# Expert weights of a mixture-of-experts tail: loaded per tile from DRAM instead of copied from a resident set

## The chip, the cores and the metric

One core of a Trainium2 chip runs the whole program. The metric is the device time of one execution in microseconds (us); the program prepares its arrays once on the host and launches once.

## What is computed

A graph network layer and a feed-forward layer with node selection (part 1, part 2), then a second graph layer and a mixture of experts (part 3). The change touches part 3's experts alone. Of the reference, that is:

```python
def _L1_ffn_ref(x, Wg, bg, bias, W1, b1, W2, b2):      # x: 6250 nodes x 256, 8 experts, 2 per node
    gate_logits = x_flat @ Wg + bg + bias
    topk_vals, topk_idx = jax.lax.top_k(gate_logits, TOP_K)
    topk_w = jax.nn.softmax(topk_vals, axis=-1)
    combine = (jax.nn.one_hot(topk_idx, NUM_EXPERTS, dtype=x.dtype) * topk_w[..., None]).sum(axis=1)
    h = jax.nn.relu(jnp.einsum('td,edh->teh', x_flat, W1) + b1)
    y = jnp.einsum('teh,ehd->ted', h, W2) + b2
    out = jnp.einsum('ted,te->td', y, combine)
...
x = x + _L1_ffn_ref(_layernorm(x, axis=-1)[None], ...)[0]
```

W1 is 8 x 256 x 512 and W2 is 8 x 512 x 256, all float32: 512 KB per expert and matrix, 8 MB together. All matmuls are float32.

## The kernel before

Nodes are handled in 49 blocks of 128 (BLOCKS). Parts 1 and 2 write a normalised copy of the nodes. Between part 2 and part 3 stands a short stage of 7 batches of 7 blocks (BATCHES, MB): SP (SyncE) loads a batch from `base_d` (line 521), VectorE adds to it, SP writes it out (line 524), VectorE normalises it, and SP writes seven blocks of `table1` (line 527). Two buffers (`bbuf`) alternate: the load of batch t waits on `m_out[t % 2]`, that is until everything batch t - 2 wrote has landed. In this stage, at t == 1, SP also issues the two loads that bring **all** expert weights into SBUF (`ew1_sb`, `ew2_sb`, 4 MB each, lines 532 and 533), on the same queue.

Part 3 is a software pipeline, `all_steps1`, in which step i does three things in eight slices e = 0 to 7: the edge sums of block i (one-hot tiles made by VectorE, lines 1290 and 1293; TensorE builds and applies them, lines 1910 and 1926), the node work of block i - 1 (gates, normalisation, slots in a sorted list of rows), and from step 6 on two **expert tiles** ("a pair"), j = 2 * pair and 2 * pair + 1. An expert tile is 128 rows of `sorted_d` that belong to one expert. VectorE writes the list of tiles (`tile_i`: the expert in row 0, the first row in row 1). The 88 tiles of pairs 0 to 43 run inside the steps (IN_LOOP = 88), the other 18 (88 to 105) after the last step, in an end phase that has nothing else to do.

Per tile j, with buffer q = j % 2, the work is:

- SP, `load_tile`: reads the tile's first row from `tile_i` into a register, waits `r_tr` (tile j - 2 transposed) and `r_w2` (tile j - 2's gate read), and loads 128 x 265 numbers `tok[q]` (line 482).
- TensorE: `turn_tokens` transposes them (line 1700), ScalarE copies that to `tokT[q]` (1665); `tile_hidden` multiplies by `wt1[q]` (1969, 16 matmul instructions); ScalarE applies bias and relu (1673); `tile_output` multiplies by `wt2[q]` (1977, 8 instructions).
- VectorE: `first_weights` copies the expert's W1 from `ew1_sb` to `wt1[q]` (line 1371, 128 x 1024) and its bias (1372). `second_weights` waits for the tile's tokens and for the addition of tile j - 2 to have landed, copies gate and node numbers (1381, 1382) and W2 to `wt2[q]` (1383, 128 x 1024). `take_result` multiplies by the gate (1390).
- GpSimd: `add_result` adds the result to `out` with an indirect DMA (659), each only after the one before has landed.

In the end phase the orders are: TensorE `end_tile(j)`: turn j, hidden j - 1, output j - 2. VectorE: first weights j, result j - 2, second weights j. SP: `load_tile` 88, 89, then a wait until GpSimd's eight rows of padding (line 675) are in `sorted_d`, then 90 to 105. The padding is computed by `fill_rows`, which needs one small matmul (2022) that TensorE issues behind turn 88, turn 89 and hidden 88.

In the rows, PE is TensorE, DVE VectorE, ACT ScalarE, POOL GpSimd and SP SyncE; a "q" behind a name (SPq) is that engine's issue of DMAs. `w_sb` and `onehot` are the names under which the tile buffers live (`wt1[0]`, `wt2[0]`, `tok`, `tokT`, `res` in `w1_sb`/`w2_sb`; `wt1[1]`, `wt2[1]` in `onehot`), `arena` is the resident set.

Of the kernel before, what the change touches and what calls it, by code (L numbers as in the profile page):

```python
# [8 lines left out]
I32 = mybir.dt.int32  # L9
# [58 lines left out]
def gnn_kernel(nc, x, edge_ints, dst_lanes, src_lanes, norm0, norm1_lanes, wrel, wr, br, w1, b1, w2, b2,  # L68
# [9 lines left out]
    with ctx:  # L78
# [14 lines left out]
        ew1_sb = arena[:, 0:EXPERTS * KD * EHID].rearrange("p (e k n) -> p e k n", e=EXPERTS, k=KD)  # L93
        ew2_sb = arena[:, EXPERTS * KD * EHID:].rearrange("p (e c n) -> p e c n", e=EXPERTS, c=EC)
# [153 lines left out]
        def stage3_w2(n):  # L248
# [49 lines left out]
        s_ew = sem("s_expert_weights_in")  # L298
# [21 lines left out]
        g1 = {n: sem(f"g1_{n}") for n in ("in", "idx", "rows", "lanes", "rel", "oh", "sum", "add", "done")}  # L320
# [18 lines left out]
        r_tr, r_tT, r_w1, r_w2, r_hid, r_relu, r_y, r_res = (  # L339
            sem(f"r_{n}") for n in ("transposed", "tokensT", "first_weights", "second_weights", "hidden", "relu",  # L340
                                    "result", "taken"))
        r_add, r_blank, r_blank_list, r_lost = (
# [63 lines left out]
        def _(sp):  # L406
# [68 lines left out]
            row_sp = sp.alloc_register("tile_row_sp")  # L475

            def load_tile(j, q):
# [39 lines left out]
            for t in range(BATCHES + 1):  # L517
# [168 lines left out]
        def _(dve):  # L686
# [630 lines left out]
            def general_sums():  # L1317
# [3 lines left out]
                with dve.Fori(0, GROUPS) as g:  # L1321
                    tiles = bass.ds(TG * g, TG)
                    dve.tensor_copy(idx[:, 0, :], lane_dst.bitcast(I32)[:, tiles]).then_inc(g1["idx"], 1)
                    dve.tensor_copy(ewt[:, 0, :], lane_w[:, tiles]).then_inc(g1["lanes"], 1)
                    with dve.Fori(0, WINDOWS) as w:
# [4 lines left out]
                        dve.wait_ge(g1["lanes"], g + 1)  # L1330
# [60 lines left out]

            def tile_work(node, pair, e):
# [3 lines left out]
                if pair is not None:  # L1396
                    for q in range(2):
                        if e == 2 + q:
                            first_weights(2 * pair + q, q)
                        if e == 3 + q:  # L1400
                            second_weights(2 * pair + q, q, pair)
# [96 lines left out]
            def end_tile(j, q, times):  # L1498
                first_weights(j, q)
                take_result(j - 2, q, END_BANKS)  # L1500
                second_weights(j, q, times)
# [26 lines left out]
            for q in range(2):  # L1528
                first_weights(IN_LOOP + q, q)
                if q == 0:  # L1530
                    fill_rows()
            for q in range(2):
                second_weights(IN_LOOP + q, q, IN_LOOP // 2)
# [9 lines left out]
        def _(act):  # L1543
# [123 lines left out]
            def tile_relu(j, q, banks):  # L1667
                act.wait_ge(r_hid, j + 1)
                act.wait_ge(r_w1, j + 1)
# [24 lines left out]
        def _(pe):  # L1694
# [269 lines left out]
            def tile_hidden(j, q, bank):  # L1964
# [145 lines left out]
```

## Time and profile before

| what | value |
|---|---|
| median of 3 runs | 5944.17 us (5941.24 to 5996.15) |
| the profiled execution's own time | 5949.7 us |
| its span, first to last instruction | 5947.6 us |
| mean granted TensorE clock | 0.914 of full speed |
| parts 1 and 2 | 0 to about 3155 us |
| selection and the 7 batches | about 3155 to 3335 us |
| part 3, the 49 + 1 steps | about 3335 to 5785 us |
| the end phase, tiles 88 to 105 | about 5785 to 5947.6 us |

In a row of a timeline the first number is the start, the second the time from there to the end, and the bracket holds the idle time of that engine before the row and what ended it. A row may hold several instructions of the same kind (xN). A granted clock of 1.00 in a windows row is TensorE's upper level (2.4 GHz), 0.50 the lower one (1.2 GHz). "To landing" is the time from a DMA's issue until its data has arrived.

### The profile page before, as it was taken

How to read it: one execution, taken by the hardware profiler on the slowest of the kernel's cores; microseconds unless marked ns; L12 is line 12 of the kernel's file. 1: busy time of each engine (PE TensorE's matmuls, PEld its weight loads, DVE VectorE, ACT ScalarE, POOL GpSimd, SP SyncE). 2: the span in 40 equal slices, each digit the busy share in tenths (PEclk: the TensorE clock that was granted, in tenths of full speed). 3: DMA queues.
4: the chain of work that ended last, by engine and by line, in shares of the span. 5: the costliest groups of instructions: out<-in, count | busy, mean ns of one | idle time of the engine just before them, and what ended most of it. 6: DMA issues, size and time to landing. Idle time of an engine off the chain costs nothing. (4 is left out here: it accounts for less than half of the span.)

```text
span 5947.6 us, 108159 instructions
## 1 busy us (share of the span) xinstructions
PE 5176.9 (87%) x35472; PEld 4524.0 (76%) x35472; DVE 3763.1 (63%) x11836; ACT 1135.9 (19%) x2448; POOL 1936.5 (33%) x1847
## 2 busy tenths in 40 slices
PE   6888886999999999998993599999999999999975
PEld 2333336888888888888882589999999999999975
DVE  3222225676666666677664787777777777777772
ACT  1111110111111111111110122222222222222221
POOL 0000006777777777777760000111111111111012
PEclk9999997899888888899985799999999999999987
DMA  3333324333333333333333300111111111110112
GB/s 144 135 127 128 134 121 118 105 107 105 106 106 101 101 99 100 104 103 107 107 94 109 106 15 23 24 24 24 24 24 24 24 23 22 24 24 22 23 28 37
DMA packets 241903, 442.75 MB, mean 74 GB/s; under 512 B 81224, under 2 KB 177232, under 8 KB 235056
## 3 DMA queue, kind: packets, MB, share of 16 engines
q0 software_dynamic: 97968, 240.34, 15.4%
q1 hardware_dynamic: 122704, 86.00, 5.1%
q10 hardware_dynamic: 21168, 115.61, 4.9%
q8 instruction: 34, 0.56, 0.0%
q14 instruction: 29, 0.24, 0.0%
HBM read 279.88 MB, written 156.86 MB: 73 GB/s over the span
## 5 line engine op out<-in xcount | busy, mean ns | idle before, releaser
L600 POOL DMA_INDIRECT ring<-table,idx x1617 | 1657.6, 1025 | 1390.5 <-DVE idx L816 911.8
L1926 PE MATMUL ps_y<-ring,acc 128*128 128x128 f32 x9604 | 1236.6, 282 | 6.6 <-ACT ring L1619 6.6
L1926 PEld LDWEIGHTS ps_y<-ring,acc 128*128 128x128 f32 x9604 | 1177.7, 199 | 17.3 <-ACT ring L1619 14.8
L1748 PE MATMUL ps_seg<-onehot,ring 128*128 128x64 f32 x6468 | 878.4, 304 | 54.3 <-DMA ring<-table,idx 54.3
L1748 PEld LDWEIGHTS ps_seg<-onehot,ring 128*128 128x128 f32 x6468 | 874.9, 221 | 57.3 <-DMA ring<-table,idx 38.2
L1910 PE MATMUL ps_seg<-ring 128*128 128x128 f32 x4998 | 689.3, 281 | 239.1 <-DVE ring L1293 234.9
L1910 PEld LDWEIGHTS ps_seg<-ring 128*128 128x128 f32 x4998 | 625.8, 195 | 259.9 <-DVE ring L1293 150.3
L659 POOL DMA_INDIRECT out_x<-w_sb x106 | 168.7, 1592 | 1798.2 <-DVE w_sb L1390 1575.5
L1293 DVE TENSOR_SCALAR ring<-iota_w,pair,pair_w 128x128 f32<-128x128 f32 x2499 | 698.5, 341 | 0.0
L1619 ACT ACTIVATE ring<-ps_seg 128x512 f32<-128x512 f32 (+1 forms) x686 | 384.0, 560 | 1247.7 <-PE ps_seg L1910 1246.1
L1715 PE MATMUL ps_seg<-arena,hT 128*128 128x512 f32 x1176 | 540.6, 611 | 0.0
L1290 DVE TENSOR_TENSOR ring<-iota_w,pair 128x512 f32<-128x512 f32 (+1 forms) x686 | 440.1, 642 | 138.2 <-PE ps_seg L1910 117.7
L1787 PEld LDWEIGHTS ps_y<-arena 128*128 128x128 f32 x3528 | 429.6, 196 | 110.7 <-DVE arena L942 96.8
L1787 PE MATMUL ps_y<-arena 128*128 128x102 f32 x3528 | 440.3, 280 | 73.5 <-DVE arena L942 73.5
L768 DVE COPY arena<-ps_seg 128x512 f32<-128x512 f32 x196 | 135.4, 691 | 532.9 <-PE ps_seg L1715 532.9
L1715 PEld LDWEIGHTS ps_seg<-arena,hT 128*128 128x128 f32 x1176 | 228.3, 198 | 270.9 <-issue 270.6
L832 DVE TENSOR_SCALAR onehot<-iota_w,drel,ewt 128x64 f32<-128x64 f32 x1617 | 377.3, 334 | 13.5
L651 POOL DMA_INDIRECT sorted_d<-h,slot_i x98 | 96.0, 979 | 751.5 <-DVE slot_i L1258 736.6
L1592 ACT ACT_TABLE_LOAD x48 | 61.6, 1283 | 1320.4 <-DVE mv L876 1320.4
L1771 PE MATMUL ps_seg<-arena,ones_bf 128*128 128x459 bf16 (+8 forms) x1764 | 233.7, 279 | 52.7 <-DVE arena L928 41.3
L942 DVE TENSOR_TENSOR arena<-iota_w,arena 128x1152 f32<-128x1152 f32 x196 | 266.3, 1359 | 7.9
L1771 PEld LDWEIGHTS ps_seg<-arena,ones_bf 128*128 128x128 bf16 x1764 | 166.6, 103 | 127.4 <-DVE arena L928 50.8
(310 smaller groups left out, 5721.0 us busy)
## 6 DMA issues: line engine op xcount, KB each, us to landing
table<-arena ACTq DMA_DIRECT2D x49, 2048.0 KB, 6.6
ring<-table,idx POOLq DMA_INDIRECT x1617
w_sb<-sorted_d SPq DMA_DIRECT2D x106, 132.5 KB, 2.1
arena<-in_ew SPq DMA_DIRECT2D x2, 4096.0 KB, 19.8
xa<-in_x SPq DMA_DIRECT2D x49, 128.0 KB, 5.2
xb<-in_x SPq DMA_DIRECT2D x49, 128.0 KB
base_d<-base ACTq DMA_DIRECT2D x49, 128.0 KB
w_sb<-base_d SPq DMA_DIRECT2D x7, 896.0 KB, 6.0
```

The lines of the kernel that those rows point to most:

```text
L600: pool.indirect_dma_start(ring[:, s, t, :], None, table0, bass.IndirectOffsetOnAxis(ap=idx[:, s, t:t + 1], axis=0)).then_inc(l0["rows"][s] ...
L832: ins = dve.tensor_scalar(onehot[:, s, t, :], iota_w[:, 0:WIN], drel[:, s, t:t + 1], ewt[:, s, t:t + 1], ALU.is_equal, ALU.mult)
L942: dve.tensor_tensor(at_rank[k % 2][:, :, :], iota_w[:, :].unsqueeze(1).broadcast_to([P, SPLIT, P]), rank[:, tiles].unsqueeze(2).broadcast_ ...
L1290: dve.tensor_tensor(side_dst[c % 2][:, 0:n, :], iota_w[:, :].unsqueeze(1).broadcast_to([P, n, P]), pair[:, 0, b0:b0 + n].unsqueeze(2).broa ...
L1293: ins = dve.tensor_scalar(side_src[c % 2][:, j, :], iota_w[:, :], pair[:, 1, b0 + j:b0 + j + 1], pair_w[:, b0 + j:b0 + j + 1], ALU.is_equa ...
L1619: act.activation(edge_sum[c % 2][:, 0:n * P], ps_edge[c % 2][:, 0:n * P], ACT.Copy).then_inc(e_out, 1)
L1715: ins = pe.matmul(t_banks[c % 4][:, :], hT[:, q, k * P:(k + 1) * P], wrel_sb[:, k, c * CH:(c + 1) * CH], start=(k == 0), stop=(k == KD - 1))
L1748: ins = pe.matmul(ps_sum[s][:, k * WIN:(k + 1) * WIN], ring[:, s, t, k * P:(k + 1) * P], onehot[:, s, t, :], start=(t == 0), stop=(t == TG ...
L1771: pe.matmul(ps_rank[:, d * BUCKETS:end], ones_bf[:, :], tiles(0, SPLIT + 1 - d), start=(d == 1), stop=False, skip_group_check=True)
L1787: ins = pe.matmul(ps_tab[:, 0:2 * BUCKETS], at_rank[k % 2][:, t, :], fields[k % 2][:, t, :, :].rearrange("p a b -> p (a b)"), start=(k == ...
L1910: ins = pe.matmul(ps_edge[c % 2][:, j * P:(j + 1) * P], side_dst[c % 2][:, j, :], side_src[c % 2][:, j, :], start=True, stop=True)
L1926: ins = pe.matmul(ps_side[:, k * P:(k + 1) * P], rows, edge_sum[c % 2][:, j * P:(j + 1) * P], start=(b == 0 and k == 0), stop=(b == BUCKET ...
```

## The change

The resident set, its two loads in the batch stage, and TensorE's wait for it (`s_ew`) go away. `load_tile` on SP now also reads the tile's expert number, and issues after `tok[q]` two further loads of 512 KB each, straight into `wt1[q]` and `wt2[q]`. VectorE keeps the bias copy (`tile_bias`) and the gate and node copies (`tile_gate`); the two 128 x 1024 copies per tile are gone. TensorE's hidden and output matmuls wait on the DMAs' semaphores.

```diff
@@ sync @@
             def load_tile(j, q):
                 at_row = tile_register(sp, row_sp, 1, j, SPARE_ROW)
+                e = tile_register(sp, expert_sp, 0, j, EXPERTS - 1)
                 wait(sp, r_tr, j - 1)
-                wait(sp, r_w2, j - 1)
+                wait(sp, r_gate, j - 1)
                 sp.dma_start(tok[q], sorted_d[bass.ds(at_row, P), :]).then_inc(r_in[q], 16)
+                wait(sp, r_hid, j - 1)
+                sp.dma_start(wt1[q], ew1[bass.ds(e, 1), :, :].rearrange("e (k p) n -> p (e k) n", p=P)
+                             ).then_inc(r_wt1[q], 16)
+                wait(sp, r_y, j - 1)
+                sp.dma_start(wt2[q], ew2[bass.ds(e, 1), :, :].rearrange("e (c p) n -> p (e c) n", p=P)
+                             ).then_inc(r_wt2[q], 16)
+                hold(sp)
...
-                if t == 1:
-                    sp.wait_ge(s_tab, 16)
-                    sp.dma_start(ew1_sb, ew1.rearrange("e (k p) n -> p e k n", p=P)).then_inc(s_ew, 16)
-                    sp.dma_start(ew2_sb, ew2.rearrange("e (c p) n -> p e c n", p=P)).then_inc(s_ew, 16)
@@ vector @@
-            def first_weights(j, q):
+            def tile_bias(j, q):
                 e = tile_expert(j)
                 wait(dve, r_relu, j - 1)
                 hold(dve)
-                dve.tensor_copy(wt1[q], ew1_sb[:, bass.ds(e, 1), :, :].rearrange("p e k n -> p (e k) n"))
-                dve.tensor_copy(bt1[q], eb1_sb[:, bass.ds(e * EC, EC)]).then_inc(r_w1, 1)
+                dve.tensor_copy(bt1[q], eb1_sb[:, bass.ds(e * EC, EC)]).then_inc(r_bias, 1)
...
-            def second_weights(j, q, times):
+            def tile_gate(j, q, times):
                 e = tile_expert(j)
                 dve.wait_ge(r_in[q], 16 * (times + 1))
                 wait(dve, r_add, 16 * (j - 1))
-                wait(dve, r_y, j - 1)
                 hold(dve)
                 dve.tensor_copy(gate_t[q], tok[q][:, bass.ds(GATES_AT + e, 1)])
-                dve.tensor_copy(node_t[q], tok[q][:, NODE_AT:ROW].bitcast(I32))
-                dve.tensor_copy(wt2[q], ew2_sb[:, bass.ds(e, 1), :, :].rearrange("p e c n -> p (e c) n")
-                                ).then_inc(r_w2, 1)
+                dve.tensor_copy(node_t[q], tok[q][:, NODE_AT:ROW].bitcast(I32)).then_inc(r_gate, 1)
...
             def take_result(j, q, banks):
                 dve.wait_ge(r_y, j + 1)
+                dve.wait_ge(r_gate, j + 1)
                 wait(dve, r_add, 16 * (j - 1))
@@ tensor @@
-            def tile_hidden(j, q, bank):
+            def tile_hidden(j, q, times, bank):
                 pe.wait_ge(r_tT, j + 1)
-                pe.wait_ge(r_w1, j + 1)
+                pe.wait_ge(r_wt1[q], 16 * (times + 1))
...
-            def tile_output(j, q, bank):
+            def tile_output(j, q, times, bank):
                 pe.wait_ge(r_relu, j + 1)
-                pe.wait_ge(r_w2, j + 1)
+                pe.wait_ge(r_wt2[q], 16 * (times + 1))
```

ScalarE's relu waits on `r_bias` where it waited on `r_w1`. In a branch that this input does not take (`general_sums`), one semaphore is merged into another.

On SP, in the loop of the end phase (two tiles per turn of the loop, tokens in `tok[0]` and `tok[1]`), the rows before are these; "waits" names the semaphores:

```order
L393 TENSOR_LOAD tile_i
L394 ISA
L482 ISA [waits r_second_weights,r_transposed]
L482 DMA w_sb<-sorted_d 128x265
L393 ISA
L393 TENSOR_LOAD tile_i
L482 ISA [waits r_second_weights,r_transposed]
L482 DMA w_sb<-sorted_d 128x265
```

and of the change, from the end of the even tile (the load of W2 into `wt2[0]`) to that of the odd one:

```order
L488 DMA w_sb<-in_ew 128x4x256 [waits r_result]
L392 ISA
L392 TENSOR_LOAD tile_i
L393 ISA
L392 TENSOR_LOAD tile_i
L483 ISA [waits r_gate_copied,r_transposed]
L483 DMA w_sb<-sorted_d 128x265
L485 ISA [waits r_hidden]
L485 DMA onehot<-in_ew 128x2x512
L488 DMA onehot<-in_ew 128x4x256 [waits r_result]
```

Between two token loads (line 483) there now stands a load of W2 that waits for `r_result`, the output matmul of the tile two before.

In the batch stage, SP's rows before, from the writes of batch 0 to the load of batch 2 (`w_sb<-base_d`):

```order
L527 DMA table<-acc 256x1x128 x6
L532 DMA arena<-in_ew 128x16x512 [waits s_table_moved]
L533 DMA arena<-in_ew 128x32x256
L521 DMA w_sb<-base_d 128x7x256 [waits m_out0]
L524 DMA x_d<-w_sb 128x7x256 [waits m_x2]
```

and of the change:

```order
L535 DMA table<-acc 256x1x128 x6
L529 DMA w_sb<-base_d 128x7x256 [waits m_out0]
L532 DMA x_d<-w_sb 128x7x256 [waits m_x2]
```

The load of batch 2 now follows the writes directly.

## Rows read from the trace of the kernel before

**Rows 1.** Windows: stretch, length, busy (instructions) by engine, TensorE clock, DMA share, GB/s.
```profile
3335.00:5785.00 2450.00, 2294.74 (x18408) 2213.05 (x18406) 1882.03 (x6896) 688.69 (x1468) 236.69 (x186) 0.97 0.10 23
5785.00:5947.60 162.60, 90.92 (x470) 79.76 (x470) 45.00 (x125) 27.44 (x90) 36.53 (x26) 0.77 0.21 36
```
**Rows 2.** Timeline of the batch stage: start, length, engine, line, operation.
```profile
3238.03 4.60 SPq L527 DMA_DIRECT2D table<-acc  x7
...
3242.68 0.61 SPq L532 DMA_DIRECT2D arena<-in_ew  x1
...
3243.33 4.46 SPq L533 DMA_DIRECT2D arena<-in_ew  x1
...
3247.83 15.06 SPq L521 DMA_DIRECT2D w_sb<-base_d  x1
...
3271.38 2.86 DVE L1140 SCALAR_TENSOR_TENSOR w_sb<-acc,sel,w_sb 128x256 f32<-128x256 f32 x7 [24.88 <-DMA w_sb<-base_d]
...
3301.84 5.02 SPq L527 DMA_DIRECT2D table<-acc  x7
...
3315.51 2.86 DVE L1140 SCALAR_TENSOR_TENSOR w_sb<-acc,sel,w_sb 128x256 f32<-128x256 f32 x7 [2.44 <-DMA w_sb<-base_d]
```
**Rows 3.** Line 533, the 4096 KB load of W2: time to landing.
```profile
DMA to landing us min/median/max: 25.5/25.5/25.5
```
**Rows 4.** Groups of instructions, 4000 to 5650 us: busy, mean ns of one, idle before.
```profile
L1371 DVE COPY w_sb<-arena 128x1024 f32 x33 | 22.5, 683 | 0.0
```
**Rows 5.** Waits, 4000 to 5650 us: who waited for whom, us, times, longest.
```profile
PE ps_seg L1910 <- DVE ring L1293: 86.4, 32, 2.7
```
**Rows 6.** Timeline of two steps of part 3, the first one without expert tiles.
```profile
3510.99 0.94 PE L1910 MATMUL ps_seg<-ring 128*128 128x128 f32 x6 [2.79 <-DVE ring L1293]
...
5650.55 0.42 DVE L1265 TENSOR_TENSOR w_sb<-xa,ps_h 128x256 f32<-128x256 f32 x1 [2.02 <-PE ps_h L1958]
...
5662.01 1.35 SPq L482 DMA_DIRECT2D w_sb<-sorted_d  x2
...
5666.27 1.52 PE L1910 MATMUL ps_seg<-ring 128*128 128x128 f32 x6 [2.71 <-DVE ring L1293]
...
5675.86 0.15 DVE L1381 COPY w_sb<-w_sb 128x1 f32 x1
...
5701.42 0.42 DVE L1265 TENSOR_TENSOR w_sb<-xa,ps_h 128x256 f32<-128x256 f32 x1 [2.02 <-PE ps_h L1958]
```
**Rows 7.** Page, part 6: DMA issues of a tile's tokens, KB each, us to landing.
```profile
w_sb<-sorted_d SPq DMA_DIRECT2D x106, 132.5 KB, 2.1
```
**Rows 8.** Line 521, the seven 896 KB loads of batches: time to landing.
```profile
DMA to landing us min/median/max: 5.7/6.0/23.5
```
**Rows 9.** Timeline of the end phase.
```profile
5785.75 74.19 SPq L482 DMA_DIRECT2D w_sb<-sorted_d  x10
...
5793.52 0.39 PE L2022 MATMUL ps_seg<-w_sb,before 128*128 128x8 f32 x2 [0.40 <-DVE w_sb L1488]
...
5817.47 0.38 PE L1700 MATMUL ps_seg<-ident,w_sb 128*128 128x128 f32 x2
...
5870.41 0.69 PE L1700 MATMUL ps_t<-ident,w_sb 128*128 128x128 f32 x2 [4.64 <-DMA w_sb<-sorted_d]
...
5921.87 0.41 PE L1700 MATMUL ps_seg<-ident,w_sb 128*128 128x128 f32 x2 [1.29 <-DMA w_sb<-sorted_d]
```
**Rows 10.** Windows of three bursts of TensorE in the end phase (columns as in 1).
```profile
5854.90:5861.80 6.90, 6.87 (x26) 6.03 (x27) 1.64 (x5) 1.52 (x5) 1.28 (x1) 0.56 0.24 39
5870.40:5876.40 6.00, 5.97 (x26) 5.38 (x26) 1.64 (x5) 1.53 (x5) 1.20 (x1) 0.65 0.24 28
5885.10:5890.60 5.50, 5.45 (x26) 4.89 (x26) 1.50 (x5) 1.52 (x5) 1.25 (x1) 0.71 0.20 24
```
**Rows 11.** Timeline of the last step of part 3.
```profile
5763.35 3.75 PE L1969 MATMUL ps_h<-w_sb 128*128 128x128 f32 x16
...
5768.46 3.75 PE L1977 MATMUL ps_y<-w_sb,hid 128*128 128x256 f32 x8 [0.70 <-issue]
```

More of the change, by code:

```diff
@@ L319, in gnn_kernel @@
         c_bflag = sem("c_bflag")
-        g1 = {n: sem(f"g1_{n}") for n in ("in", "idx", "rows", "lanes", "rel", "oh", "sum", "add", "done")}
+        g1 = {n: sem(f"g1_{n}") for n in ("in", "idx", "rows", "rel", "oh", "sum", "add", "done")}
         e_dec, e_oh, e_built, e_out, e_sum, e_side = (
@@ L338, in gnn_kernel @@
         r_in = [sem(f"r_tokens_in{q}") for q in range(2)]
-        r_tr, r_tT, r_w1, r_w2, r_hid, r_relu, r_y, r_res = (
-            sem(f"r_{n}") for n in ("transposed", "tokensT", "first_weights", "second_weights", "hidden", "relu",
+        r_tr, r_tT, r_bias, r_gate, r_hid, r_relu, r_y, r_res = (
+            sem(f"r_{n}") for n in ("transposed", "tokensT", "bias_copied", "gate_copied", "hidden", "relu",
                                     "result", "taken"))
+        r_wt1 = [sem(f"r_first_weights_in{q}") for q in range(2)]
+        r_wt2 = [sem(f"r_second_weights_in{q}") for q in range(2)]
         r_add, r_blank, r_blank_list, r_lost = (
@@ L1322, in general_sums @@
                     tiles = bass.ds(TG * g, TG)
-                    dve.tensor_copy(idx[:, 0, :], lane_dst.bitcast(I32)[:, tiles]).then_inc(g1["idx"], 1)
-                    dve.tensor_copy(ewt[:, 0, :], lane_w[:, tiles]).then_inc(g1["lanes"], 1)
+                    dve.tensor_copy(idx[:, 0, :], lane_dst.bitcast(I32)[:, tiles])
+                    dve.tensor_copy(ewt[:, 0, :], lane_w[:, tiles]).then_inc(g1["idx"], 1)
                     with dve.Fori(0, WINDOWS) as w:
@@ L1329, in general_sums @@
                         dve.wait_ge(g1["rel"], k + 1)
-                        dve.wait_ge(g1["lanes"], g + 1)
+                        dve.wait_ge(g1["idx"], g + 1)
                         for t in range(TG):
@@ L1398, in tile_work @@
                         if e == 2 + q:
-                            first_weights(2 * pair + q, q)
+                            tile_bias(2 * pair + q, q)
                         if e == 3 + q:
-                            second_weights(2 * pair + q, q, pair)
+                            tile_gate(2 * pair + q, q, pair)
                     if e == 6:
@@ L1498, in end_tile @@
             def end_tile(j, q, times):
-                first_weights(j, q)
+                tile_bias(j, q)
                 take_result(j - 2, q, END_BANKS)
-                second_weights(j, q, times)
+                tile_gate(j, q, times)
             dve.wait_ge(m_out[0], M_OUT * ((BATCHES + 1) // 2))
@@ L1528, in _ @@
             for q in range(2):
-                first_weights(IN_LOOP + q, q)
+                tile_bias(IN_LOOP + q, q)
                 if q == 0:
@@ L1532, in _ @@
             for q in range(2):
-                second_weights(IN_LOOP + q, q, IN_LOOP // 2)
+                tile_gate(IN_LOOP + q, q, IN_LOOP // 2)
             for j in range(IN_LOOP + 2, IN_LOOP + 4):
@@ L1668, in tile_relu @@
                 act.wait_ge(r_hid, j + 1)
-                act.wait_ge(r_w1, j + 1)
+                act.wait_ge(r_bias, j + 1)
                 wait(act, r_y, j - 1)
@@ L1991, in tile_work @@
                         wait(pe, r_relu, j)
-                        tile_hidden(j, q, hidden)
+                        tile_hidden(j, q, pair, hidden)
                     if e == 5 + 2 * q:
                         wait(pe, r_res, j)
-                        tile_output(j, q, result)
+                        tile_output(j, q, pair, result)
             def end_turn(j, q, times):
@@ L1999, in end_turn, with end_hidden, end_output @@
                 turn_tokens(j, q, times, END_BANKS[q][0])
-            def end_hidden(j, q):
+            def end_hidden(j, q, times):
                 pe.wait_ge(r_relu, j - 1)
-                tile_hidden(j, q, END_BANKS[q][1])
-            def end_output(j, q):
+                tile_hidden(j, q, times, END_BANKS[q][1])
+            def end_output(j, q, times):
                 pe.wait_ge(r_res, j - 1)
-                tile_output(j, q, END_BANKS[q][2])
+                tile_output(j, q, times, END_BANKS[q][2])
             def end_tile(j, q, times):
                 end_turn(j, q, times)
-                end_hidden(j - 1, 1 - q)
-                end_output(j - 2, q)
+                end_hidden(j - 1, 1 - q, times + q - 1)
+                end_output(j - 2, q, times - 1)
             def all_results():
@@ L2029, in all_results @@
                         end_tile(2 * m + q, q, m)
-                end_hidden(TILES - 1, 1)
-                end_output(TILES - 2, 0)
-                end_output(TILES - 1, 1)
+                end_hidden(TILES - 1, 1, TILES // 2 - 1)
+                end_output(TILES - 2, 0, TILES // 2 - 1)
+                end_output(TILES - 1, 1, TILES // 2 - 1)
             both_ways0(pe, early_flag0(pe), first0, step0, last0, all_windows, block0)
@@ L2055, in _ @@
                 general_sums()
-            pe.wait_ge(s_ew, 32)
             pe.wait_ge(s_kv, 7)
```

6 lines of the change are left out of this document (2 added, 4 removed).

## Prediction, made before the changed kernel ran

> **What bounds the kernel now.** I read the page's forty slices first, for where the engines are busy, then a table of windows that cuts the run into its parts, then timelines of the three places that the change touches. TensorE is busy in the steps of part 3 for 2294.7 of 2450 us, at a clock of 0.97 with only 23 GB/s of DMA traffic [rows 1]. So in the steps TensorE's own work sets the time and the DMA engines are nearly empty. The end phase is another thing: 90.9 of 162.6 us busy, clock 0.77 [rows 1]. There a chain of waits sets the time. The batch stage is a third: TensorE does nothing, and VectorE waits 24.88 us for one 896 KB load [rows 2].
>
> **Batch stage: a gain.** Batch 2's load is issued at 3247.83 and its VectorE work starts at 3271.38, 28.75 us after SP had issued the last write of batch 0 (3238.03 + 4.60 = 3242.63) [rows 2]. Ahead of it in SP's queue stand 8192 KB of weights, landed at 3243.33 + 25.5 = 3268.8 [rows 2, 3]. The same step without weights is seen at the end of the stage: last write issued at 3301.84 + 5.02 = 3306.86, next batch of that buffer starts at 3315.51, 8.65 us later [rows 2]. With the weights gone batch 2 starts at 3242.63 + 8.65 = 3251.3, so 20.1 us earlier. Batches 4 and 6 hang on batch 2's buffer with the same distances: from 3271.38 to 3315.51 are 44.13 us for two rounds [rows 2], and this stays. Part 3 begins after batch 6. Term: **-20 us** (-18 to -22). Nothing covers it, as TensorE is idle.
>
> **Steps of part 3: no gain and no loss.** Each pair loses four VectorE copies of 683 ns [rows 4], 2.73 us per step, 120 us over 44 pairs. TensorE's only long wait in a step is 2.7 us for VectorE's one-hot tiles in slice 2 (32 times, 86.4 us) [rows 5]. The copies stand behind that wait within the step. Before the step begins, VectorE itself waits 2.02 us for TensorE [rows 6], so whatever it saves in slices 2 to 4 is lost again in that wait. And a step with no expert tiles, hence without copies, has the same stall, 2.79 against 2.71 us [rows 6]. Term: 0. The step is 5701.42 - 5650.55 = 50.9 us [rows 6].
>
> The added loads are hidden here by TensorE's work. SP issues them behind the tokens at 5662.01 [rows 6]. What they take I bound from two rows. Many bytes in one stream: 8192 KB from 3242.68 to 3268.8, 26.1 us; less 2.1 us, what a small load takes [rows 7], that is 2.9 ns per KB [rows 2, 3]. One transfer of middle size: 896 KB in 5.7 us against 132.5 KB in 2.1, 4.7 ns per KB [rows 7, 8]. A pair moves 2 x 132.5 + 4 x 512 = 2313 KB, in 2.1 + 6.3 to 2.1 + 10.3 us, so all is there at 5670 to 5675. The tightest user is the second tile's tokens: behind 1156 KB they land at 5662 + 2.1 + 5.5 = 5669.6 at the latest estimate, and VectorE reads them at 5675.86 [rows 6]. Cover gone, each us of lateness would cost 44 us. The waits `r_hid` and `r_y` point to the pair before and are long met. The load of `xb` behind them is used a step later.
>
> **End phase: a loss.** Four things change, and one decides. (a) VectorE's copies of W1 and W2 go, 0.68 us each, the second one in the chain from addition to next token load. (b) At the start, tokens of tile 88 are issued at 5785.75 [rows 9], and those of 89 now stand behind 1024 KB: they land 1156 x 2.9 to 4.7 ns = 3.4 to 5.4 us behind tile 88's. TensorE transposes 89 before hidden 88 and before the small matmul at 5793.52 [rows 9], on which the padding waits. That matmul moves by 2 to 4 us, I take +3. (c) The main one: SP is in order, and W2 of tile j may be issued only when output j - 2 is done, for it overwrites the buffer that this output reads. The tokens of tile j + 1 are issued behind it. TensorE's very next work after output j - 2 is to transpose tile j + 1. So between any two bursts TensorE waits for: the semaphore (0.2, a choice), W2, 2.1 + 379.5 KB x 2.9 to 4.7 ns = 3.2 to 3.9 us, and the tokens behind it, 0.4 to 0.6. SP's own work between the issues (a register load costs about 0.7: two token issues take 1.35 us with one in between [rows 6]) gives 0.2 + 0.4 + 1.4 + 2.1 = 4.1 and lies inside. Sum 3.8 to 4.7; I take 4.5, near the single transfer, since these are single transfers and the addition to `out` runs beside them.
>
> What follows the wait is a burst: transpose, hidden, output. After a gap of 4.64 us it takes 6.0 us [rows 9, 10], others 5.5 and 6.9, at granted clocks of 0.56 to 0.71 [rows 10], so a gap leaves TensorE at its lower level for most of a burst. Per tile that makes 4.5 + 6.0 = **10.5 us** (3.8 + 5.5 = 9.3 to 4.7 + 6.9 = 11.6). Before, turns 91 to 105 lie 14 tiles apart, (5921.87 - 5817.47) / 14 = 7.46 us per tile [rows 9], since there two tiles share each wait. (d) Turn 91 followed output 88 at once (5817.47); now the first gap of 4.5 stands there.
>
> Turn 105 so moves by 3 + 4.5 + 14 x (10.5 - 7.46) = 3 + 4.5 + 42.6 = +50 us. Behind it the last results and two additions run as before (output 105's W2 is 4 us behind output 103, about as long as hidden 105 and output 104 take). The old chain's wait, for additions to `out`, should no longer end last: an addition now has 10.5 us per tile, where it had 7.46.
>
> By the Trainium skill (DMA: Bandwidth & Descriptors, Anatomy of one DMA) a DMA costs about 2.0 us fixed and its bytes at 436 GB/s, so W2 would take 3.2 us, my lower bound; a tile would then be 0.7 us cheaper and the sum 10 us less. That page fits a GpSimd queue; no row here shows a lone 512 KB load.
>
> **Sum.** -20 + 0 + 50 = +30 us on the span of 5947.6 (own time 5949.7, 5.5 us over the median of 5944.2). I put it on the median: **5974 us**, +0.5%.
>
> **Rivals.**
> - *The clock stays low in the end phase.* Every tile now has a gap of its own. At the lower level hidden and output take 3.75 us each [rows 11], so a burst 7.7 and a tile 12.2: 14 x 1.7 = 24 more, 5998; with a gap of 5.2 us (additions beside the loads) 12.9, 6008. For it: a burst of 6.9 us at 0.56 [rows 10]. Against: bursts after gaps of the same length mostly come back to the upper level on their way [rows 10]. From 12.6 us per tile on it is slower by over 1%. The Trainium skill (TensorE: Matmul & The Clock Gate, HAM oscillation) tells of a kernel in which the wait for each tile's DMA made every tile start cold; that is this rival. The rows of before agree as far as the start of a burst goes. Chance 0.17, half of it past 1%.
> - *The steps get slower.* 2313 KB at up to 350 GB/s fall into a third of every step, beside TensorE's reads of the same memory. If that or late tokens cost 1 us per step, 44 more: 6018. It decides from 0.7 us per step. Against: VectorE's seven operations take 2.86 us both at 3271 beside heavy traffic and at 3315 [rows 2], and 6 us of slack. Chance 0.09.
> - *The end phase keeps its pace.* If W2 lands fast and the clock stays up, additions bind again at 7.46: -20 + 3 = 5927. A burst wholly at the upper level would be about 4 us, so the gap had to be under 3.5, below my bound. Chance 0.07.
> - *VectorE's 120 us do count.* If its work set the step in a way I overlook: 5974 - 120 = 5854. Against: the three facts under "Steps". Chance 0.05.
> - The forecast, 9.3 to 11.6 us per tile, -18 to -22, 5957 to 5989: 0.62.
>
> **Numbers.** Forecast and low clock together make 0.79; the range takes in both, with 7 us below for the batch stage and the start: 5950 to 6008. About 1% (59 us) is what a measurement of this kernel tells from no change. Faster by over 1% is only the last rival, 0.05; slower the steps and half of the low clock, 0.09 + 0.09 = 0.18; within 1%: 0.77.
>
> **What would show it.** Batch 2's wait of 24.9 us falls to about 5, and part 3 begins 20 us earlier. The step stays at 50.9 us with the 2.7 us stall, and VectorE's wait at a step's end grows by about 2.7. In the end phase TensorE waits about 4.5 us before every transpose instead of 0.9 to 4.8 in turns, each token load is issued 1 to 2 us after an output has ended, and turns 91 to 105 lie 10.5 us apart. I am wrong if turns keep 7.5 us, if steps change length, or if a wait of hidden or output on its weights shows in the steps.

## The result, and the profile after

| | before | after |
|---|---|---|
| median | 5941.08 us (9 runs, 5908.95 to 5996.15) | 5988.22 us (9 runs, 5982.62 to 6001.64) |
| span of the profiled execution | 5947.6 us | 5993.1 us |
| mean granted clock | 0.914 | 0.913 |

The time is 1.0082 times that of before (95% interval 1.0058 to 1.0106): 0.8% slower, +47 us on the medians, +45.5 on the spans. 5974 had been forecast, in a range of 5950 to 6008.

Where it went, from one trace each. "Batches" is from the first row of batch 0 to the last of batch 6, "steps" from the first to the last of the 49 rows of VectorE that take the finished block (L1265, L1268 after), "end" from the last of these to the end.

| stretch | before | after | difference | predicted |
|---|---|---|---|---|
| up to batch 0 | 3229.4 | 3226.5 | -2.9 | 0 |
| batches | 88.5 | 66.9 | -21.6 | -20 |
| batches to steps | 91.9 | 91.6 | -0.3 | 0 |
| steps | 2369.3 | 2377.8 | +8.5 | 0 |
| end | 168.5 | 230.3 | +61.8 | +50 |

The first stretch differs between executions of any kernel here: batch 0 began between 3192.0 and 3252.1 us in the traces of this study. That is why what follows goes by distances inside a trace. How far such a distance scatters is seen in the five further traces of the kernel after that experiment 5 made with the end phase unchanged: "end" took 229.7 to 236.4 us there, and a tile of it 11.38 to 11.81.

The batch stage after, start and length first. Batch 2's load follows the writes of batch 0 at once, and the idle time before its work is 3.51 us, where [rows 2] had 24.88:

```profile
3235.06 4.60 SPq L535 DMA_DIRECT2D table<-acc  x7
...
3241.27 0.39 SPq L529 DMA_DIRECT2D w_sb<-base_d  x1
...
3247.03 2.86 DVE L1143 SCALAR_TENSOR_TENSOR w_sb<-acc,sel,w_sb 128x256 f32<-128x256 f32 x7 [3.51 <-DMA w_sb<-base_d]
```

Two windows of after, columns as in [rows 1]. In the steps DMA traffic grew from 23 to 61 GB/s, and TensorE's busy time and clock are the same; in the end phase they are 104.45 of 228.10 us at 0.73:

```profile
3315.00:5765.00 2450.00, 2295.94 (x18388) 2214.15 (x18387) 1779.53 (x6694) 687.43 (x1466) 235.79 (x186) 0.97 0.22 61
5765.00:5993.10 228.10, 104.45 (x470) 93.47 (x470) 25.66 (x102) 27.43 (x90) 36.62 (x27) 0.73 0.42 109
```

The end phase of after, first TensorE's timeline (L1700 transpose of the tokens, L1969 hidden, L1977 output):

```profile
5808.24 0.66 PE L1700 MATMUL ps_seg<-ident,w_sb 128*128 128x128 f32 x2 [6.05 <-DMA w_sb<-sorted_d]
5808.69 3.62 PE L1969 MATMUL ps_h<-w_sb 128*128 128x128 f32 x16
5812.10 2.67 PE L1977 MATMUL ps_y<-onehot,hid 128*128 128x256 f32 x8
5819.82 0.69 PE L1700 MATMUL ps_t<-ident,w_sb 128*128 128x128 f32 x2 [5.05 <-DMA w_sb<-sorted_d]
...
5967.91 0.66 PE L1700 MATMUL ps_seg<-ident,w_sb 128*128 128x128 f32 x2 [5.17 <-DMA w_sb<-sorted_d]
```

And SP's timeline between two of these bursts (L488 is W2, L483 the next tile's tokens, L485 its W1):

```profile
5814.80 0.37 SPq L488 DMA_DIRECT2D onehot<-in_ew  x1
5816.71 0.35 SPq L483 DMA_DIRECT2D w_sb<-sorted_d  x1
5817.25 0.37 SPq L485 DMA_DIRECT2D w_sb<-in_ew  x1
```

The whole chain of one gap is in these rows: the output ends at 5814.77 (5812.10 + 2.67), SP issues W2 at 5814.80 and the next tile's tokens at 5816.71, and TensorE transposes these at 5819.82. Turns (transposes) 91 to 105 lie (5967.91 - 5808.24) / 14 = **11.41 us** apart, against 7.46 in [rows 9]. The window over these 14 tiles splits it, 83.62 / 14 = 5.97 busy and 5.43 idle:

```profile
5808.20:5967.90 159.70, 83.62 (x364) 74.88 (x365) 12.16 (x56) 21.33 (x70) 21.75 (x14) 0.76 0.44 113
```

### The profile page after: what moved, and what is told of

Read it like the earlier page. It is cut to its first block and busy times, and to the rows that moved or that the text cites. A ratio compares the mean times of both kernels' runs of the same rounds, so it can differ in the third digit from the quotient of the medians.

```text
span 5993.1 us, 108491 instructions
## 1 busy us (share of the span) xinstructions
PE 5189.4 (87%) x35472; PEld 4535.3 (76%) x35472; DVE 3643.9 (61%) x11624; ACT 1135.8 (19%) x2448; POOL 1933.6 (32%) x1847
## 3 DMA queue, kind: packets, MB, share of 16 engines
HBM read 382.64 MB, written 156.86 MB: 90 GB/s over the span
## 5 line engine op out<-in xcount | busy, mean ns | idle before, releaser
L603 POOL DMA_INDIRECT ring<-table,idx x1617 | 1655.5, 1024 | 1379.8 <-DVE idx L819 899.4
## 6 DMA issues: line engine op xcount, KB each, us to landing
w_sb<-sorted_d SPq DMA_DIRECT2D x106, 132.5 KB, 3.5
```

The source lines that it names most:

```text
L603: pool.indirect_dma_start(ring[:, s, t, :], None, table0, bass.IndirectOffsetOnAxis(ap=idx[:, s, t:t + 1], axis=0)).then_inc(l0["rows"][s] ...
```

## The experiments

### 1. Tokens no longer behind the wait for the output just ended

W2 of tile j-1 is loaded behind tokens and W1 of tile j. The bytes and the condition on each load are the same. The edit, shortened:

```diff
                 sp.dma_start(wt1[q], ew1[...]).then_inc(r_wt1[q], 16)
-                wait(sp, r_y, j - 1)
-                sp.dma_start(wt2[q], ew2[bass.ds(e, 1), :, :]...).then_inc(r_wt2[q], 16)
+                late = tile_register(sp, late_sp, 0, j - 1, EXPERTS - 1)
+                wait(sp, r_y, j - 2)
+                sp.dma_start(wt2[1 - q], ew2[bass.ds(late, 1), :, :]...).then_inc(r_wt2[1 - q], 16)
```

> The kernel after, with one thing changed in SP's queue from tile 88 on: W2 of tile j-1 is issued behind tokens and W1 of tile j, instead of W2 of tile j ahead of the tokens of tile j+1. The same bytes, the same waits on each transfer, all of the computation. Theory (the end phase is long because the tokens of a tile stand behind a load that has to wait for the output just ended): tokens of tile j are now issued one burst earlier, the gap of 5.3 us before every transpose goes, and the end phase is bound by the additions to out again, as in the kernel before: turns 91 to 105 7.5 us apart per tile instead of 11.4, 14 x 3.9 = 55 us less, and about 6 us less at its start. Own span about 5993 - 55 - 6 = 5932, median about 5927. Rival A (the bytes themselves, 1156 KB per tile beside the additions): the turns stay at 11 us or more per tile, 5985 to 5995. Rival B (the gap goes but TensorE's clock stays low): 8.5 to 9.5 us per tile, about 5950 to 5965.

Measured: turns 91 to 105 are (5932.36 - 5827.64) / 14 = 7.48 us apart; "end" is 170.2 us; median 5924.45, 0.9973 of before (0.9948 to 0.9998). Tokens land 2.1 us after their issue (median). TensorE's timeline shows gaps of uneven length again, some short enough for a burst at the upper level:

```profile
5866.87 0.44 PE L1738 MATMUL ps_t<-ident,w_sb 128*128 128x128 f32 x2 [1.71 <-DMA w_sb<-sorted_d]
5867.17 2.05 PE L2007 MATMUL ps_h<-w_sb,onehot 128*128 128x128 f32 x16
5869.05 1.89 PE L2015 MATMUL ps_y<-w_sb,hid 128*128 128x256 f32 x8
5874.99 0.66 PE L1738 MATMUL ps_seg<-ident,w_sb 128*128 128x128 f32 x2 [4.05 <-DMA w_sb<-sorted_d]
```

60.1 of the 61.8 us are back, with all bytes still moved; about 61 had been expected. So the loss is the place in SP's queue, and not the 1156 KB per tile (rival A), and rival B's 8.5 to 9.5 us per tile did not come either. The pace of before shows again. In these 104.7 us VectorE's gate copy waits 78.5 us, in 14 waits, for an addition to `out` to land, so that chain binds the phase; experiment 6 takes that wait away.

### 2. Is it the size of W2?

For tiles 90 to 105 half of W2 is loaded. The kernel was executed once. The edit, with its numbers written out:

```diff
-sp.dma_start(wt2[q], ew2[bass.ds(e, 1), :, :]...)
+sp.dma_start(wt2[q][:, 0:2, :], ew2[bass.ds(e, 1), 0:2 * P, :]...)
```

> The kernel after; for tiles 90 to 105 only half of W2 (256 KB, two of four row groups) is loaded, the other half keeps old weights, so that part of the result is left out. The waits and their order stay. Theory (the gap is made of the W2 transfer, the tokens behind it, and fixed costs of two issues): at the 2.9 to 4.7 ns per KB of my bounds the gap of 5.3 falls by 256 KB x 2.9 to 4.7 = 0.7 to 1.2 us; per tile from 11.4 to 10.2 to 10.7, 5976 to 5983 in all. Rival (the gap is a fixed chain of issue, register load and landing, not bytes): per tile stays at 11.2 or more. If the burst grows shorter as well (since a shorter gap keeps the clock up) the tile goes below 10.2.

Measured: 10.17 us per tile, at the low end of what the theory gave, and not by its terms. The window over the 14 tiles:

```profile
5779.70:5922.10 142.40, 87.59 (x365) 77.76 (x365) 12.15 (x56) 21.40 (x70) 21.76 (x14) 0.68 0.42 104
```

Idle (142.40 - 87.59) / 14 = 3.91 us, 1.5 less; busy 6.26, 0.3 more at a clock of 0.68. Half of W2 lands 2.7 us after its issue, all of it 3.8 (medians in this phase): 1.1 us for 256 KB, 4.3 ns per KB, within my bounds. The other 0.4 us are the tokens': they land 2.1 us after their issue here, the bare time of [rows 7], and 3.6 in the kernel after. With W2 halved the gap is no more than the time between SP's two issues (1.5 to 1.9 us) and a small load (2.1). The shorter gap did not keep the clock up. (The one execution took 5949.94 us, less than the 5976 to 5983 that had been expected; its batch 0 began at 3200.1, 26 us earlier than in the kernel after, so the whole time says little.)

### 3. Is it the clock?

TensorE gets 20 matmuls that nobody needs behind every output of the end phase, so that it is busy in the gap. One execution.

```diff
                 end_output(j - 2, q, times - 1)
+                for _ in range(20):
+                    pe.matmul(ps_seg[1][:, 0:P], ident[:, :], ident[:, :], start=True, stop=True)
```

> The kernel after, with 20 matmuls of 128 x 128 on the identity into an unused bank behind every output of the end phase (tiles 90 to 103), so that TensorE is busy in the gap. All of the computation, 280 matmuls added. Theory (a burst takes 6.1 us because the gap before it lowered the clock): the fillers take 0.21 us each at the upper level, 4.3 us, and lie within the gap of 5.3; the burst after it runs at the upper level, about 4 us; per tile 11.4 - 2.1 = 9.3, 14 x 2.1 = 29 us less, span about 5964. Rival (the clock has no part in it, the burst waits for ScalarE and for loads): per tile 11.4 or, where the fillers overrun the gap, more, span 5993 to 6010.

Measured: 9.65 us per tile, "end" 207.3, 23 us less, where 29 had been expected. Every burst now runs at the upper level; the one shown takes 3.97 us, from the start of the transpose to the end of the output at 5841.38. TensorE's timeline (the 20 fillers are recorded as 40 instructions):

```profile
5831.50 4.63 PE L2014 MATMUL ps_seg<-ident 128*128 128x128 f32 x40
5837.41 0.41 PE L1700 MATMUL ps_seg<-ident,w_sb 128*128 128x128 f32 x2 [1.28 <-DMA w_sb<-sorted_d]
5837.66 2.00 PE L1969 MATMUL ps_h<-w_sb 128*128 128x128 f32 x16
```

The window over the 14 tiles, fillers among the busy time:

```profile
5818.30:5953.30 135.00, 118.92 (x924) 112.64 (x925) 12.17 (x56) 21.34 (x70) 21.75 (x14) 1.00 0.52 136
```

So about 2.0 of the 5.97 us of a burst are the price of the idle time before it. (It came out above the expected 9.3 since output and next transpose lie 5.7 us apart here instead of 5.4.) Work that nobody needs makes the end phase of the kernel after shorter.

### 4. The batch stage alone

The kernel before, its two weight loads moved behind the loads of part 3's first block.

```diff
-                if t == 1:
-                    sp.wait_ge(s_tab, 16)
-                    sp.dma_start(ew1_sb, ew1.rearrange("e (k p) n -> p e k n", p=P)).then_inc(s_ew, 16)
...
             block1(0, None)
+            sp.wait_ge(s_tab, 16)
+            sp.dma_start(ew1_sb, ew1.rearrange("e (k p) n -> p e k n", p=P)).then_inc(s_ew, 16)
...
```

> The kernel before, with its two loads of all expert weights (8192 KB) moved in SP's queue from between batch 0 and batch 2 to behind the loads of part 3's first block; VectorE's first copy of weights waits for them instead of TensorE before part 3. All of the computation. Theory (the 8192 KB delay base rows of batch 2 by standing ahead of them): batch 0 to batch 6 takes 64.6 us as in the kernel after, instead of 86.1, the rest as before: 21.5 us less, span about 5926, median about 5920. The steps' distance from the first decode of part 3 to the issue of tile 88's tokens stays at 2454. Rival (the batch stage got faster since VectorE or the memory was freed by something else in the change): batch stage stays at 86, median 5941. A second rival: the 8192 KB, now beside the first two steps, slow these by more than 2 us.

Measured: batches 67.2 us instead of 88.5, so 21.3 us less and within 0.3 us of the kernel with the weights gone. (The expectation counts to the first row of batch 6, so 86.1 and 64.6; here it is 64.8.) Steps 2368.4, end 166.2: the 8192 KB, now beside the first steps, cost them nothing. Batch 2 waits 3.53 us where [rows 2] has 24.88, in the timeline:

```profile
3211.07 4.60 SPq L527 DMA_DIRECT2D table<-acc  x7
...
3217.27 0.39 SPq L521 DMA_DIRECT2D w_sb<-base_d  x1
...
3223.06 2.86 DVE L1138 SCALAR_TENSOR_TENSOR w_sb<-acc,sel,w_sb 128x256 f32<-128x256 f32 x7 [3.53 <-DMA w_sb<-base_d]
```

The whole gain of the change is thus to be had without the change. The median is 5901.33, 0.9935 of before (0.9913 to 0.9958): by this ratio -38.6 us, 25 to 52, where about 21 had been expected. The stretches behind batch 0 explain 24.5 of it; what more there is lies before batch 0, where the code is the same and executions differ. I leave it open.

### 5. Why did the steps take 8.5 us longer?

This the prediction had at nothing. Lengths of single steps, from one hand-over row of VectorE (L1265, L1268 after) to the next, are of two kinds in every kernel. Two steps that follow each other in the kernel before, the first 50.85 us long and the second 49.23; TensorE's timeline at the stall of [rows 5]:

```profile
4757.30 0.94 PE L1910 MATMUL ps_seg<-ring 128*128 128x128 f32 x6 [2.70 <-DVE ring L1293]
4758.07 3.22 PE L1926 MATMUL ps_y<-ring,acc 128*128 128x128 f32 x16
...
4808.15 0.94 PE L1910 MATMUL ps_seg<-ring 128*128 128x128 f32 x6 [2.69 <-DVE ring L1293]
4808.92 1.95 PE L1926 MATMUL ps_y<-ring,acc 128*128 128x128 f32 x16
```

The windows behind the two stalls:

```profile
4757.30:4762.60 5.30, 5.30 (x32) 5.30 (x33) 4.37 (x15) 0.49 (x1) 0.00 (x0) 0.68 0.00 0
4808.20:4812.20 4.00, 4.00 (x36) 4.00 (x37) 3.87 (x13) 0.81 (x2) 0.00 (x0) 1.00 0.00 0
```

After the same stall, the granted clock is 0.68 in the long step and 1.00 in the short one. The long step costs 1.63 us more than the short one. In the kernel after the stall is 0.1 us longer, in TensorE's timeline:

```profile
4737.98 1.23 PE L1910 MATMUL ps_seg<-ring 128*128 128x128 f32 x6 [2.80 <-DVE ring L1296]
```

VectorE's timeline, in the same step of after, just ahead of the one-hot tiles for which TensorE waits:

```profile
4734.81 0.42 DVE L1190 TENSOR_TENSOR y<-z 128x256 f32<-128x256 f32 x1
4735.49 0.43 DVE L1193 TENSOR_TENSOR xa<-y,xb 128x256 f32<-128x256 f32 x1 [0.25 <-DVE y L1190]
```

And the same two operations in the kernel before:

```profile
4754.25 0.42 DVE L1187 TENSOR_TENSOR y<-z 128x256 f32<-128x256 f32 x1
4754.80 0.43 DVE L1190 TENSOR_TENSOR xa<-y,xb 128x256 f32<-128x256 f32 x1
```

From one start to the next are 0.68 us after and 0.55 before: VectorE pauses 0.12 to 0.13 us longer there, once per step. Six kernels were run on the cause of it and of the 8.5 us, each once.

Four more 512 KB loads per pair, each into an area of its own that nothing reads:

```diff
+                    sp.dma_start(arena[:, (2 * q) * KD * EHID:(2 * q + 1) * KD * EHID]
+                                 .rearrange("p (k n) -> p k n", k=KD), ew1[bass.ds(e, 1), :, :]...)
                 sp.dma_start(wt1[q], ew1[bass.ds(e, 1), :, :]...)
```

> The kernel after; within the steps every weight load is made twice, first into a scratch area that nothing reads and then as before, so a pair moves 4361 instead of 2313 KB through SP's queue. All of the computation. It asks why the steps (last use of the hand-over row at 5762.8 minus its first at 3385.0 = 2377.8 us, against 2369.3 in the kernel before) take 8.5 us longer. Theory S1 (the bytes of the weights cost it, beside TensorE's work or ahead of other loads): doubled, the steps' distance grows by another 8 us, to 2386. Theory S2 (not the bytes): it stays at 2376 to 2379. If the loads are not hidden any more (second tile's tokens behind 2180 KB, at my bounds landing 8.4 to 12.3 us after SP's issue, with 13.8 us until they are read), a wait of transposes or hidden on DMA appears in the steps and costs 1 us per step or more, 2420 and up.

VectorE's copies put back:

```diff
+                    dve.tensor_copy(arena[:, (3 + q) * 1024:(4 + q) * 1024], arena[:, 0:1024])
                 dve.tensor_copy(bt1[q], eb1_sb[:, bass.ds(e * EC, EC)]).then_inc(r_bias, 1)
...
+                    ins = dve.tensor_copy(arena[:, (5 + q) * 1024:(6 + q) * 1024], arena[:, 1024:2048])
```

> The kernel after; VectorE makes four copies of 128 x 1024 per step again, where the kernel before made them (from and to a scratch area that nothing reads), and the weights are loaded from DRAM all the same. All of the computation, 176 copies added. It tests whether VectorE's 120 us count, and whether their going away is what made the steps longer. Theory (they lie beside TensorE's work): the steps' distance stays within 2 us of 2377. Rival S3 (without the copies VectorE runs ahead, and something it then collides with costs the 8.5 us): it falls to 2369 to 2371. Rival (VectorE's work is on the path): it grows by 20 to 120 us.

Weight loads of 4 KB in the steps:

```diff
-                sp.dma_start(wt1[q], ew1[bass.ds(e, 1), :, :]...)
+                    sp.dma_start(wt1[q][:, 0, 0:8], ew1[bass.ds(e, 1), 0:P, 0:8]...)
```

> The kernel after; in the steps from the second pair on each of the four weight loads moves only 4 KB (8 columns of 128 rows) instead of 512, with the same number of issues, waits and semaphores; hidden and output use the first pair's weights, so this part of the result is left out. Theory S1 (the bytes cost the 8.5 us): the steps' distance falls back to 2369 to 2371. Theory S2 (the issues in SP's queue, or VectorE's missing copies): it stays at 2376 to 2379. The end phase is untouched: turns 91 to 105 stay 11.4 us apart.

Empty instructions in VectorE's queue ahead of part 3, 16 and 48:

```diff
+            for _ in range(16):
+                hold(dve)
             all_steps1(dve, step1)
```

> The kernel after with 16 empty instructions added in VectorE's queue ahead of part 3, outside its loops; nothing else. It asks where the 0.11 us per step come from: in every kernel with streamed weights VectorE pauses 0.12 us longer once before the one-hot tiles for which TensorE stalls (2.80 instead of 2.70 us), and the place of the pause moved by a few instructions when copies were put back. Theory P1 (the pause belongs to a place in the instruction stream, so it moves when the code is shifted): with 16 more instructions ahead, the pause shows elsewhere in the step, either still ahead of the stall (step 50.97) or behind it (50.85 to 50.86). Theory P2 (it belongs to the work, e.g. to a semaphore or a memory access of that operation): step 50.97, pause at the same operation.

> As the shift by 16, with 48 empty instructions. Theory P1: the pause shows at yet another operation, and in at least one of the two kernels the step is 50.85 to 50.86 and the short steps of 49.2 come 7 or 8 times in the 41 full steps instead of 5, so that the steps' distance is about 2369 instead of 2377. Theory P2: both kernels show steps of 50.97 and the distance stays at 2376 to 2378.

The kernel before with SP's added issues:

```diff
                 sp.dma_start(tok[q], sorted_d[bass.ds(at_row, P), :]).then_inc(r_in[q], 16)
+                    sp.dma_start(extra[q][0][:, :], ew1[bass.ds(e, 1), 0:P, 0:8]...)
+                    sp.dma_start(extra[q][1][:, :], ew2[bass.ds(e, 1), 0:P, 0:8]...)
```

> The kernel before (resident weights, VectorE's copies), with SP made to issue in the steps what it issues in the kernel after: a register load for the expert's number and two more transfers per tile, here of 4 KB each into a small area that nothing reads. All of the computation. It asks whether SP's added issues, beside VectorE's work, cost the 0.11 us per step. Theory I (SP's issues do it): long steps of 50.97 instead of 50.86, short steps 5 instead of 8 of the 41 full ones, steps' distance 2376 to 2378. Theory V (VectorE's changed code does it): the step stays 50.86 and the distance 2367 to 2370. Batch stage (88.5) and end phase (7.4 to 7.5 us per tile) as in the kernel before in both.

Measured. "Steps" is the whole stretch as above; the long step and the number of short ones are of the 41 steps from the sixth to the 46th:

| kernel | steps, us | long step | short steps |
|---|---|---|---|
| before | 2369.3 | 50.86 | 8 |
| weights loaded late (4) | 2368.4 | 50.84 | 9 |
| before, SP's issues added | 2369.4 | 50.87 | 7 |
| after | 2377.8 | 50.97 | 5 |
| reordered (1) | 2377.5 | 50.97 | 5 |
| loads doubled | 2378.1 | 50.98 | 5 |
| loads of 4 KB | 2378.3 | 50.97 | 5 |
| copies put back | 2375.9 | 50.96 | 5 |
| shifted by 16 / 48 | 2377.2 / 2377.3 | 50.97 | 5 / 5 |

The kernels of experiments 2, 3 and 6 fall in line: 2376.4, 2376.1 and 2378.2 us with streamed weights, 2367.5 with resident ones. The short steps come at regular distances, every fifth or sixth step where the long one takes 50.84 to 50.87 us, every seventh or eighth where it takes 50.96 to 50.98 (once after four). By where the first one falls, six of 41 were short in the streamed kernel of experiment 6. Why they come so is not shown.

What follows. It is not the bytes: 4 KB, single and double loads give the same, and from 4000 to 5620 us no wait on a DMA shows on TensorE or VectorE even with 4361 KB per pair (tokens of the even tile then land 2.1 us after issue, those of the odd tile, behind the even tile's weights, 5.8, medians). It is not the copies: 176 of them put back cost nothing and gave nothing back (2375.9), which also settles that VectorE's 120 us in the steps don't count. It is not SP's issues, nor the code's place as far as shifts by 16 and 48 show it (the same pause at the same operation). Not tested are VectorE's changed code and semaphores in the steps, and the changed waits of TensorE and ScalarE. With the copies back a pause of 0.1 us stood three operations earlier, before `z<-ps_seg`, and the step was as long. The cause of the pause stays open. Its price is clear: 41 steps longer by 0.10 to 0.11 are 4.3 us, three short steps fewer by 1.63 are 4.9, together 9.2 in these 41 steps; 9.1 are measured. The other seven, at both ends, give back 0.6.

### 6. Versions that beat both

The kernel of 4, and in the end phase four buffers for gate and node numbers instead of two:

```diff
-        node_t = [stage3_w2(1).bitcast(I32) for _ in range(2)]
+        node_t = [stage3_w2(1).bitcast(I32) for _ in range(4)]
...
-                wait(dve, r_add, 16 * (j - 1))
+                wait(dve, r_add, 16 * (j - 1) if n is None else 16 * (j - 3))
```

> Meant to beat both kernels. The kernel before with the late weights of e2_before_late (all weights resident), and in the end phase four buffers instead of two for a tile's gate and node numbers, its loops on VectorE and GpSimd written out. All of the computation. In the end phase of the kernel before, VectorE copies gate and nodes of tile j only when the addition of tile j-2 has landed, and the result of the tile stands behind that in its queue: addition, landing (4.1 us), three copies, result, next addition make 7.0 to 7.5 us per tile. Theory: with four buffers the result no longer waits for it, only additions follow one another at 4.1 us plus a semaphore, and TensorE's burst takes 4.0 us: turns 91 to 105 come to 5 to 6 us per tile, 14 x 1.5 to 2.5 = 20 to 35 us less than e2, median 5901 - 27 = about 5874. Rival (additions to out are slower when they follow each other at once, or TensorE's clock stays low): 7 us or more per tile, median 5895 to 5905.

Measured: median **5854.58**, 0.9872 of before (0.9846 to 0.9897), 71 us less; about 5874 had been expected. Per tile (5835.51 - 5772.99) / 14 = 4.47 us, below the 5 to 6 of the theory, with "end" 128.7. The window over the 14 tiles has TensorE at 1.00:

```profile
5773.00:5835.50 62.50, 54.95 (x365) 47.68 (x364) 29.56 (x84) 21.41 (x70) 21.19 (x13) 1.00 0.36 58
```

The same with streamed weights, on the kernel of 1:

> The kernel after with both remedies of the end phase: W2 of tile j-1 issued behind tokens and W1 of tile j (as in e1_reorder), and four buffers for gate and node numbers with written-out loops (as in e8_four_nodes). All of the computation. It asks what streaming costs once nothing queues behind a wait. e8, with resident weights, has 4.47 us per tile there. Theory (what is left is the transfer: 1156 KB per tile at 2.9 ns per KB are 3.4 us and fit, but tokens of tile j+1 still follow W2 of tile j-1, issued about 1.2 us and landing about 4 us after an output): 5.2 to 6.5 us per tile; with 8 us more in the steps, median 5855 + 8 + 14 x 0.7 to 2.0 = 5873 to 5891. Rival A (hidden completely): 4.5 us per tile, median about 5863. Rival B (additions, tokens and 1156 KB get in each other's way): 7.3 us or more, 5903 and up.

Measured: median 5912.20, 0.9946 (0.9915 to 0.9978); per tile 5.87, as the theory had it, "end" 152.5 against 128.7 and steps 2378.2. The median lies 21 us above the forecast of 5873 to 5891, in the range of rival B, whose mechanism (7.3 us or more per tile) did not come. The sum of the stretches behind batch 0 is 5934.5 - 3244.5 = 2690.0, in e8 5863.3 - 3208.3 = 2655.0, so 35 us more, where I had expected 18 to 36. The two medians come from different sessions (5925.83 and 5935.29 for the kernel before) and differ by 58; the rest beyond the 35 is not explained. The window over the 14 tiles has the DMA engines busy 0.80 of the time:

```profile
5821.30:5903.40 82.10, 60.74 (x366) 52.05 (x364) 14.17 (x56) 21.35 (x70) 20.24 (x13) 0.94 0.80 221
```

So with the tokens a burst earlier in the queue (they still follow a W2 that waits, for an older output) streaming costs 1.4 us per tile in this phase, and it hides where TensorE has 50 us of work per pair. What the 1.4 us are was not tested.

## Why the prediction held, point by point

- **Batch stage, -20**: -21.6, and -21.3 with the loads only moved. Right in mechanism and size.
- **Steps, loads hidden**: right; a pair's loads have all landed 9.5 us after the first issue (median; 8.4 to 12.4 forecast), and even doubled (15.2 us) they cost nothing.
- **Steps, VectorE's copies are off the path**: right, by the copies put back. But I had placed the time that VectorE saves in its wait at a step's end. That wait is still 2.02 us; the time went into waits for TensorE within the step: 49.8 us of the 87 that 32 steps save into those for the edge matmuls (75.2 us over 90 waits before, 125.0 over 122 after), 23.4 us into the one at line 1221, 1224 after (43.1 and 66.5). The view of waits, 4000 to 5620 us of after, who waited for whom, us, times, longest:

```profile
DVE ring L1293 <- PE ps_seg L1910: 125.0, 122, 1.4
...
PE ps_seg L1910 <- DVE ring L1296: 89.8, 32, 2.8
```

- **Steps, term 0**: wrong by 8.5 us. The step that failed is "the step is 50.9 us", read from one step: there are two lengths, and I had neither the short ones nor the 0.11 us. The runs show 0.10 to 0.11 us per step and three short steps fewer in its place. "If steps change length" was one of my signs of being wrong, and in this small measure it came. It is below the 0.7 us per step from which the rival "steps get slower" would decide, and that rival's mechanism (traffic) is refuted by the loads of 4 KB and the doubled ones. My own argument against it was empty: the two stretches in which seven operations take 2.86 us had the same heavy traffic, 360 GB/s (3269 to 3275 us) and 365 (3315 to 3319).
- **End phase, late start, +3**: turn 90 starts 33.92 us behind the last hand-over instead of 31.85, +2.1, within the 2 to 4.
- **First gap, +4.5**: from turn 90 to 91 11.55 instead of 6.48, +5.1. Right in mechanism, 0.6 short.
- **Burst, 6.0**: 5.97. Right, and experiment 3 shows that 2 us of it are the clock's.
- **Gap, 4.5**: 5.43, above the upper end of 4.7. The term for W2 was right (3.9; it landed after 3.8). The term that failed is "the tokens behind it, 0.4 to 0.6": I took their bytes at the stream's rate. They were issued 1.5 us behind W2 (1.9 for the even tiles' tokens, at the turn of SP's loop) and landed 3.6 us after that, so 1.5 + 3.6 - 3.8 = 1.3 us behind W2 by the medians; pair by pair it is 1.2 to 1.7 for most. The 0.9 us per tile make 14 x 0.93 = 13 us; the end phase came out 11.8 above the +50.
- **The rule of the Trainium skill** for W2 (DMA: Bandwidth & Descriptors, Anatomy of one DMA) gives an estimate of 3.2 us; measured are 3.6 to 4.0 on SP's queue, median 3.8, so the row's price was the better one. The sum "10 less" would have been 25 us off on the span instead of 15.
- **Rivals**: the low clock did not hold (0.76, burst 5.97 instead of 7.7); the old pace of 7.46 came only with the order changed; VectorE's time in the steps does not count.

In sum -20 + 0 + 50 = +30 had been forecast, and -21.6 + 8.5 + 61.8 = +48.7 came, less 3.2 from stretches that the change doesn't touch. That 5988 still lies in the narrow band of 5957 to 5989, by 1 us, is in part luck. The gap and the steps both came out longer than allowed for, and the band holds the tile of 11.4 us only because its upper end was made with a burst of 6.9 us, where 5.97 came.

## What to carry to other kernels

- On a queue that issues in order, as SP's does here, a load that must wait for a buffer blocks every later load, however early that one's own buffer is free. Write the queue in the order in which the waits are met (here one line moved by a tile: 60 us), before thinking of bytes.
- A gain that comes with a change may not need it: the 21 us belonged to where 8192 KB stood in a queue, and moving the loads gave them with the weights still resident.
- A wait in front of TensorE can cost twice, here 5.4 us for the wait and 2.0 for the burst behind it at a lower clock. Measure a step over many steps: with a stall of 2.7 us it had two lengths here, 1.63 us apart.

## What the runs showed of the hardware that I had not expected

- A stall of 2.7 us is followed by a stretch at a lower clock in most steps, but not in all: in 8 of 41 steps of 50.86 us it stayed at 1.00 (1.63 us less), in 5 of 41 where the step is 50.97. In all traces here the spared steps came every fifth or sixth (once after four) at the first length and every seventh or eighth at the second, though the lengths differ by a tenth of a us. No run shows why.
- Shortening the gap from 5.43 to 3.91 us idle per tile did not raise the clock (0.76, then 0.68; bursts of 5.97 and 6.26 us). It was 1.00 with work in the gap (experiment 3), and also with only (62.50 - 54.95) / 14 = 0.54 us idle per tile (four buffers); at 1.53 us it was 0.94.
- A 132.5 KB load issued 1.5 us behind a 512 KB one landed 3.6 us after its issue, 1.3 us behind the large one, and 2.1 us after its issue if the one ahead had 256 KB (medians).
- Twice the weight traffic beside TensorE's steps (474.91 MB read from DRAM in all, against 382.64 in the kernel after and 279.88 in the kernel before) cost no time there: 2378.1 against 2377.8 us.
